# Three small loads of the second layer at the program's begin, and normed rows made, turned and copied in two halves at seven norms

## The chip, the cores and the metric

The kernel runs on the 8 cores of one Trainium2 chip, one sequence per core, with no communication between the cores. The time is that of the slowest core, in microseconds of the device. Each core has TensorE (matmuls, PE in the profile), VectorE (DVE), ScalarE (ACT), GpSimd (POOL) and SyncE (SP), which issues most transfers. TensorE runs at 1.2 or at 2.4 GHz, as the chip grants it; the profile shows the granted clock as a share of full speed (0.50 or 1.00, and a mean between them over a stretch).

## The reference

A decoder of four layers on x of shape 8 x 112 x 512 (batch, tokens, width) with a context of 375 rows. Each layer is three steps, each of which norms x and adds its result to it:

```python
x = x + _L0_attn_ref(_layernorm(x, axis=-1), ...)
x = x + _L0_xattn_ref(_layernorm(x, axis=-1), ctx_2048, mask_BxS2_bk0)
x = x + _L0_ffn_ref(_layernorm(x, axis=-1), ...)
x = x + _L1_attn_ref(_layernorm(x, axis=-1), ..., L1_attn_lq1, L1_attn_lq2, L1_attn_lk1, L1_attn_lk2)
x = x + _L1_xattn_ref(_layernorm(x, axis=-1), ctx_2048, L1_xattn_decay, ...)
...
def _layernorm(x, axis=-1, eps=1e-05):
    m = jnp.mean(x, axis=axis, keepdims=True)
    v = jnp.var(x, axis=axis, keepdims=True)
    return (x - m) / jnp.sqrt(v + eps)
```

Layer 1's attention is a differential one: its second map is weighed with lambda = exp(sum(lq1 * lk1)) - exp(sum(lq2 * lk2)) + a constant. Layer 1's cross attention sums a decaying scan over the context; the decay is one number, K = sigmoid(decay). Layer 1's feed-forward uses weights rounded to -1, 0 and 1 by their mean magnitude. Layers 2 and 3 have an attention, a cross attention and a feed-forward of other kinds (layer 2's feed-forward is x times the sum of eight factors, layer 3's is a matrix with a routed low-rank part).

## The kernel before

One program per layer in a block of its own: within a block each engine has its own list of instructions, in program order, and waits on semaphores; a block ends when all engines have ended, and SP clears the former layer's semaphores in it. The layers are counted from 0 here, so the "second layer" of the title is layer 1. A set-up block ahead of layer 0 issues the first loads: x and layer 0's weights on SP, seven constants on ScalarE's queue (lines 2755 to 2759; two count up `g.loaded`, five `g.loaded_late`).

Tokens are the 112 rows (partitions), the width of 512 is the free axis, cut in DC = 4 chunks of 128 for matmuls. All norms have the same path:

- `row_stats` (line 137, VectorE): mean and variance parts of x, right after x is updated.
- `norm_scales` (lines 124 to 126, VectorE) and `inv_root` (line 118, GpSimd): 1/sqrt(var + eps) per row.
- `norm_rows` (line 132, VectorE): one operation of 112 x 512 writes the normed rows xn, and counts `xn` up.
- `turn_rows` (line 143, TensorE): four transposes of 112 x 128 into one PSUM bank, then `xn_turned`.
- a copy by ScalarE of 128 x 448 from PSUM to xnT, then `xnT`.
- the projections (`rows_matmul`, line 156, TensorE), four chunks accumulated per output.

Before the wait for `xn` TensorE runs `keep_clock` (line 150), 5 or 10 dummy matmuls, at most norms; in layer 2's attention it runs a step of the context instead (lines 1865 and 1868).

Layer 1 mixes four strands on each engine: attention, the summary of the cross attention, the norm, and `Ternary`, which sums magnitudes of the feed-forward's weights (`abs_sums` on ScalarE line 1360, `abs_sums_dve` on VectorE line 1368) and rounds them later. ScalarE's list at the begin of layer 1 is: wait for the decay and take its Exp (line 1257), one sum of magnitudes of the up weights, copy xnT (line 1127), further sums. VectorE's list is: norm, the summary's powers of the decay (lines 1194 to 1201), the product of lq (line 1005) after a wait for lq and halves, four sums of magnitudes, then the heads of queries and keys turned (line 988). TensorE's list is: five dummy matmuls, the turn, queries and keys (lines 155 to 157), the summary's weights (1218), lambda (1081), half of the values (1087), the first scores (1095). SP's list is: decay (1183), the bias b_in, lq (974), halves (975), two pieces of the up and gate weights (1599, 1600), clears, then later loads.

```python
    def tensor(pe, summary, tern):
        keep_clock(pe, g, bank[5], 5)
        pe.wait_ge(s["xn"], 1)
        turn_rows(pe, g, xn, bank[0], s["xn_turned"])
        pe.wait_ge(g.weight_in["l1a_w"], 32)
        pe.wait_ge(s["xnT"], 1)
...
    def scalar(act, summary, tern):
        next(summary)
        tern.abs_sums(act, 1, range(1, 2))
        act.wait_ge(s["xn_turned"], 1)
```

## Time and profile before

| | us |
|---|---|
| median of 3 runs (lowest, highest) | 537.65 (536.64, 538.58) |
| the profiled execution | 538.79 |
| its slowest core's span (core 4) | 537.0 |
| the other cores' spans | 528.5 to 536.2 |
| PE busy (share of the span) | 452.6 (84%) |
| DVE busy | 305.6 (57%) |
| ACT busy | 248.0 (46%) |

The profile is of one execution, read on core 4 unless a group says otherwise. Each row of a timeline is: start in us, duration in us, engine and line, operation, output <- inputs with shapes (merged rows: x and their number), and in brackets how long the engine had been idle and what released it. "PEq" is TensorE's sequencer, which here stands for the end of a block. A busy TensorE can be one at half clock.

### The profile page before, as it was taken

What the parts mean: (1) busy time and instruction counts of PE and PEld (TensorE: products, weight loads), DVE (VectorE), ACT (ScalarE), POOL (GpSimd) and SP (SyncE); (2) the same over time, 40 slices, a digit from 0 to 9 for tenths busy, and PEclk for the clock granted to TensorE, in tenths of its full rate; (3) what the DMA queues carried; (4) which work ended last, traced back from release to release, by engine and by line L of the source; (5) the groups of instructions that cost most, each with busy time, mean ns of one, the idle gap of its engine ahead of it and who ended that gap; (6) DMA issues with size and microseconds to landing.
All of it is one profiled execution on the core that took longest, in us unless ns stands there. A gap on an engine that the chain in (4) does not pass through costs nothing. (4 is left out here: it accounts for less than half of the span.)

```text
span 537.0 us, 7599 instructions; the slowest of 8 cores (528.5 to 537.0 us)
## 1 busy us (share of the span) xinstructions
PE 452.6 (84%) x2889; PEld 271.4 (51%) x2889; DVE 305.6 (57%) x692; ACT 248.0 (46%) x414; POOL 77.6 (14%) x53
## 2 busy tenths in 40 slices
PE   2699998999997976978385778889999699888984
PEld 0164453444444852552143455666784359654852
DVE  4888999998862656688784384415520343511013
ACT  3844595657866755539973131134440005440100
POOL 0311212231300000000130000165154000000000
PEclk9999999999999995957686895999999999999899
DMA  8854000001300887059910799742780894900000
GB/s 243 271 193 126 1 4 1 7 0 41 121 1 1 278 290 298 11 114 330 324 73 1 180 269 373 277 157 79 219 233 2 269 356 152 346 34 1 0 0 18
DMA packets 13269, 76.44 MB, mean 142 GB/s; under 512 B 4561, under 2 KB 5449, under 8 KB 8336
## 3 DMA queue, kind: packets, MB, share of 16 engines
q1 hardware_dynamic: 12398, 75.62, 43.6%
q8 instruction: 23, 0.38, 0.3%
q10 hardware_dynamic: 834, 0.33, 0.3%
q14 instruction: 14, 0.11, 0.1%
HBM read 75.51 MB, written 0.43 MB: 141 GB/s over the span
## 5 line engine op out<-in xcount | busy, mean ns | idle before, releaser
L814 PE MATMUL psum<-weights,l0f_ident 128*128 128x512 bf16 x225 | 54.3, 391 | 2.5 <-DVE weights L647 2.5
L118 POOL TENSOR_TENSOR row_rstd<-row_rstd,const_mhalf 112x1 f32<-112x1 f32 x12 | 6.6, 549 | 290.4 <-DVE row_rstd L126 287.7
L892 ACT ACTIVATE l0f_signs<-weights,l0f_threshold 128x1024 bf16<-128x1024 bf16 (+1 forms) x45 | 45.6, 1098 | 2.0 <-POOL weights L587 2.0
L892 ACT ACTIVATE weights<-weights,l0f_threshold 128x1024 bf16<-128x1024 bf16 x40 | 42.5, 1144 | 5.8 <-POOL weights L587 5.8
L647 DVE TENSOR_SCALAR weights<-weights 128x1024 bf16<-128x1024 bf16 (+1 forms) x115 | 41.6, 427 | 2.7 <-PE psum L814 2.2
L587 POOL TENSOR_TENSOR weights<-weights,l0f_rscale 128x1024 bf16<-128x1024 bf16 (+1 forms) x16 | 29.6, 1847 | 92.6 <-DVE weights L647 61.1
L814 PEld LDWEIGHTS psum<-weights,l0f_ident 128*128 128x128 bf16 x225 | 22.6, 101 | 31.4 <-DVE weights L647 4.1
L1992 POOL TENSOR_TENSOR weights<-weights 128x1024 f32<-128x1024 f32 x14 | 32.7, 2351 | 39.4 <-DVE l2x_shares L1970 28.0
L814 PE MATMUL psum<-l0f_steps,l0f_ident 128*128 128x512 bf16 x105 | 27.4, 403 | 5.1 <-DVE l0f_steps L647 5.1
L805 PE MATMUL psum<-l0f_signs,l0f_half_step 128*128 128x512 bf16 x85 | 22.6, 407 | 10.7 <-ACT l0f_signs L892 10.7
L582 ACT COPY weights<-psum 128x512 bf16<-128x512 bf16 x33 | 25.5, 856 | 7.5 <-PE psum L571 7.5
L150 PE MATMUL psum<-late,ident 112*112 112x448 bf16 x61 | 14.8, 394 | 12.4 <-DVE l1a_prod L132 7.5
L658 DVE SCALAR_TENSOR_TENSOR weights<-psum,l0f_deq 128x1024 bf16<-128x1024 f32 (+1 forms) x17 | 20.1, 1188 | 6.3 <-PE psum L814 6.3
L1403 ACT ACTIVATE weights<-weights,round_bias 128x2048 bf16<-128x2048 f32 x11 | 22.0, 1998 | 2.0 <-DVE weights L1394 1.5
L156 PE MATMUL psum<-weights,l2a_xnT 128*112 128x512 f32 x40 | 21.0, 680 | 2.1 <-ACT l2a_xnT L2152 0.7
L668 DVE TENSOR_REDUCE l0f_scale<-weights 128x22 f32<-128x1408 bf16 (+2 forms) x12 | 19.2, 1601 | 4.8 <-DMA weights<-in_l0f_w 4.8
L814 PEld LDWEIGHTS psum<-l0f_steps,l0f_ident 128*128 128x128 bf16 x105 | 10.6, 103 | 19.2 <-DVE l0f_steps L647 6.5
L647 DVE TENSOR_SCALAR l0f_steps<-weights 128x1024 bf16<-128x1024 bf16 (+1 forms) x55 | 19.8, 421 | 0.1
L2098 ACT ACTIVATE l2a_bqkv<-l2a_bqkv,l2x_mx 112x375 f32<-112x375 f32 x16 | 9.6, 600 | 22.2 <-DVE l2x_mx L1967 22.2
L805 PEld LDWEIGHTS psum<-l0f_signs,l0f_half_step 128*128 128x128 bf16 x85 | 8.0, 100 | 22.6 <-issue 11.6
L1360 ACT ACTIVATE psum<-weights 128x1024 f32<-128x1024 f32 x18 | 18.4, 1023 | 1.2
L156 PE MATMUL psum<-weights,l1a_xnT 128*128 128x512 f32 (+1 forms) x24 | 14.9, 778 | 4.4 <-ACT l1a_xnT L1127 4.4
(487 smaller groups left out, 888.7 us busy)
## 6 DMA issues: line engine op xcount, KB each, us to landing
...
weights<-in_l1f_up SPq DMA_DIRECT2D x1, 3968.0 KB, 23.6
...
```

The lines of the kernel that those rows point to most:

```text
L156: ins = pe.matmul(out, lhsT[:, c, :], rhs[:, c, :], start=first and c == 0, stop=last and c == chunks - 1)
L582: act.copy(dst, src).then_inc(s["moved"], 1)
L587: eng.tensor_tensor(raw_blocks[:, at, :], raw_blocks[:, at, :], rscale_blocks[:, at].unsqueeze(2).broadcast_to([P, at.stop - at.start, BLO ...
L647: dve.tensor_scalar(step[made % SLOTS][:, 0:width_of(q)].rearrange("p (k e) -> p k e", e=BLOCK), raw_blocks[:, blocks_of(q), :], least[k], ...
L658: dve.scalar_tensor_tensor(raw_blocks[:, at, :], code_sum[q % 2][:, 0:width_of(q)].rearrange("p (k e) -> p k e", e=BLOCK), LOWEST, deq_blo ...
L668: dve.tensor_reduce(scale_blocks[:, first:last], raw_blocks[:, first:last, :], AXX, ALU.max, apply_absolute_value=True).then_inc(s["scales ...
L805: ins = pe.matmul(code_sum[q % 2][:, c:c + 512], half_step[n][:], sign[(q * len(ACT_STEPS) + n) % SIGN_SLOTS][:, c:c + 512], start=n == 0, ...
L814: ins = pe.matmul(code_sum[q % 2][:, c:c + 512], ident16[:], step[made % SLOTS][:, c:c + 512], start=False, stop=last)
L892: act.activation(sign[made % SIGN_SLOTS][:, 0:width_of(q)], raw_blocks[:, blocks_of(q), :].rearrange("p k e -> p (k e)"), ACT.Sign, bias=t ...
L1360: act.activation(self.absolute, self.raw[i][:, n * self.sw:(n + 1) * self.sw], ACT.Abs, accum_out=self.asum[:, col:col + 1]).then_inc(self ...
L1403: act.activation(self.place(i, n), self.raw[i][:, self.part(n)], ACT.Sign, bias=self.g.round_bias[:, 1:2]).then_inc(self.s["tern"], 1)
L1992: pool.tensor_tensor(total, total, term, ALU.add).then_inc(g.factor_added, 1)
```

## The change

Three loads leave SP's list of layer 1 (the decay, lq and halves) and are issued on ScalarE's queue in the set-up block, behind the seven constants; they count up `g.loaded_late`, whose full count is now 128. The waits for their own semaphores become waits for that count, and VectorE's wait for the constants in layer 0 too.

At seven norms (layer 1's attention, the three of layer 2, the three of layer 3) the normed rows are made in two operations of 112 x 256, each half is turned by TensorE into a PSUM bank of its own as soon as it is there, ScalarE copies each half after its turn, and the first user of xnT waits for the second half only before its third chunk. In layer 2's feed-forward VectorE waits for both halves before it adds the bias to x. SP's wait for `xn_turned` in layer 1 is for 2. The other norms stay as they are. Below, layer 2's cross attention and layer 3's feed-forward stand for the norms that are edited in the same way.

```diff
@@ -130,6 +130,41 @@
 def norm_rows(dve, g, b, out, ready):
     dve.tensor_scalar(out, g.x[:, b, :], g.mv[:, b, 0:1], g.rstd[:, b, :], ALU.subtract, ALU.mult).then_inc(ready, 1)
+
+
+HALF = (slice(0, 256), slice(256, 512))
+
+
+def norm_halves(dve, g, out, ready):
+
+    for h in range(2):
+        dve.tensor_scalar(out[:, HALF[h]], g.x[:, 0, HALF[h]], g.mv[:, 0, 0:1], g.rstd[:, 0, :],
+                          ALU.subtract, ALU.mult).then_inc(ready, 1)
+
+
+def turn_halves(pe, g, rows, banks, ready, done):
+
+    for h in range(2):
+        pe.wait_ge(ready, h + 1)
+        for c in range(2):
+            ins = pe.transpose(banks[h][:, c * S:(c + 1) * S], rows[:, (2 * h + c) * P:(2 * h + c + 1) * P], g.ident[0:S, 0:S])
+        ins.then_inc(done, 1)
+
+
+def copy_halves(act, out, banks, ready, done):
+
+    for h in range(2):
+        act.wait_ge(ready, h + 1)
+        act.copy(out[:, 2 * h:2 * h + 2, :], banks[h][:, 0:2 * S].rearrange("p (c t) -> p c t", c=2)).then_inc(done, 1)
+
+
+def rows_as_turned(pe, out, lhsT, rhs, turned):
+
+    for c in range(DC):
+        if c % 2 == 0:
+            pe.wait_ge(turned, c // 2 + 1)
+        ins = pe.matmul(out, lhsT[:, c, :], rhs[:, c, :], start=c == 0, stop=c == DC - 1)
+    return ins
 def row_stats(dve, g, b, ready):
@@ -719,7 +754,7 @@
             form(0)
             block_maxima(4)
             form(1)
-            dve.wait_ge(g.loaded_late, 80)
+            dve.wait_ge(g.loaded_late, 128)
             scale_sums(0)
             block_maxima(5)
             dequantized_scales(0)
@@ -947,9 +982,8 @@
     w = g.weight["l1a_w"]
     wo = L.sb("wo", [P, DC, D])
     bo = L.sb("bo", [S, D])
-    lq = L.sb("lq", [HD, 4])
+    lq, halves = g.l1_lq, g.l1_halves
     lam = L.sb("lam", [P, 4])
-    halves = L.sb("halves", [P, 2])
     bias = L.sb("bias", [P, 1])
     xn, xnT = L.sb("xn", [S, D]), L.sb("xnT", [P, DC, P])
     prod = g.l1_prod = L.sb("prod", [P, 4608])
@@ -965,14 +999,10 @@
     square, scales = pool_prod[0][:, 2048:2048 + DC * S], pool_prod[0][:, 2560:2560 + DC * S]
     mx, rs, rs2 = L.sb("mx", [P, TG]), L.sb("rs", [P, TG]), L.sb("rs2", [P, TG, 2])
     oT = L.sb("oT", [P, DC, S])
-    s = L.sems("stats small_in lam_mul lam_sum lam_exp var rstd xn xn_turned xnT proj wo_in turned "
+    s = L.sems("stats lam_mul lam_sum lam_exp var rstd xn xn_turned xnT proj wo_in turned "
                "scores shifted exps diff heads head_rows head_rows2 square square_sum scales o_out y x_done dve_link")
     g.l1_sems.update({f"attn_{key}": val for key, val in s.items()})
     bank = g.bank
-
-    def sync(sp):
-        sp.dma_start(lq[:], d["l1a_l"]).then_inc(s["small_in"], 16)
-        sp.dma_start(halves[:], d["l1a_halves"]).then_inc(s["small_in"], 16)
     def late_sync(sp):
         sp.dma_start(bo[:], d["l1a_bo"].broadcast_to([S, D])).then_inc(s["wo_in"], 16)
@@ -998,10 +1028,10 @@
         dve.memset(xnT[:].rearrange("p c (g t) -> p c g t", g=G)[:, :, :, TG:], 0.0)
         link(dve.memset(bias[:], EPS / (1.0 - LAM_INIT) ** 2))
         norm_scales(dve, link, g, s["var"], s["rstd"])
-        norm_rows(dve, g, 0, xn[:], s["xn"])
+        norm_halves(dve, g, xn, s["xn"])
         next(summary)
-        dve.wait_ge(s["small_in"], 32)
+        dve.wait_ge(g.loaded_late, 128)
         dve.tensor_tensor(lq[:, 0:2], lq[:, 0:2], lq[:, 2:4], ALU.mult).then_inc(s["lam_mul"], 1)
         tern.abs_sums_dve(dve, 1, range(4, 8))
         dve.wait_ge(s["proj"], 1)
@@ -1070,11 +1100,9 @@
     def tensor(pe, summary, tern):
         keep_clock(pe, g, bank[5], 5)
-        pe.wait_ge(s["xn"], 1)
-        turn_rows(pe, g, xn, bank[0], s["xn_turned"])
+        turn_halves(pe, g, xn, (bank[0], bank[3]), s["xn"], s["xn_turned"])
         pe.wait_ge(g.weight_in["l1a_w"], 32)
-        pe.wait_ge(s["xnT"], 1)
-        rows_matmul(pe, bank[1][:, :], xnT, w[:, :, 0:D]).then_inc(s["proj"], 1)
+        rows_as_turned(pe, bank[1][:, :], xnT, w[:, :, 0:D], s["xnT"]).then_inc(s["proj"], 1)
         rows_matmul(pe, bank[2][:, :], xnT, w[:, :, D:2 * D]).then_inc(s["proj"], 1)
         next(summary)
         pe.wait_ge(s["lam_mul"], 1)
@@ -1123,9 +1151,10 @@
     def scalar(act, summary, tern):
         next(summary)
         tern.abs_sums(act, 1, range(1, 2))
-        act.wait_ge(s["xn_turned"], 1)
-        act.copy(xnT[:].rearrange("p c (g t) -> p c g t", g=G)[:, :, :, 0:TG],
-                 bank[0][:, 0:DC * S].rearrange("p (c g t) -> p c g t", c=DC, g=G)).then_inc(s["xnT"], 1)
+        for h in range(2):
+            act.wait_ge(s["xn_turned"], h + 1)
+            act.copy(xnT[:, 2 * h:2 * h + 2].rearrange("p c (g t) -> p c g t", g=G)[:, :, :, 0:TG],
+                     bank[3 * h][:, 0:2 * S].rearrange("p (c g t) -> p c g t", c=2, g=G)).then_inc(s["xnT"], 1)
         tern.abs_sums(act, 1, (2, 3, 0))
         tern.abs_sums(act, 0, range(0, 3))
         act.wait_ge(s["lam_sum"], 1)
...
@@ -1168,19 +1197,18 @@
     win, wout = g.weight["l1x_win"], g.weight["l1x_wout"]
     b_in, b_out = g.weight["l1x_b_in"], g.l1_xn[0:1, :]
-    decay = L.sb("decay", [1, 4])
+    decay = g.l1_decay
     wsum = L.sb("wsum", [1, 1])
     back, wcol = L.sb("back", [KC, NKC]), L.sb("wcol", [KC, NKC])
     memT, midT = L.sb("memT", [P, DC]), g.l1_xnT[:, :, 0:S]
     mid_rows = g.l1_prod[:, 2176:2176 + D]
     Q = P // DC
-    s = L.sems("decay_in b_out decay_exp powers weights_col back turned_back weights weighed memT mid midT spread dve_link")
+    s = L.sems("b_out decay_exp powers weights_col back turned_back weights weighed memT mid midT spread dve_link")
     g.l1_sems.update({f"summary_{key}": val for key, val in s.items()})
     bank = g.l1_spread = g.bank[4]
     COL, BACK, MEM, MID = 0, 8, 16, 24
     def sync(sp):
-        sp.dma_start(decay[:, 0:1], d["l1x_decay"]).then_inc(s["decay_in"], 16)
         load(sp, g, d, "l1x_b_in")
     def late_sync(sp):
@@ -1253,7 +1281,7 @@
         yield
     def scalar(act):
-        act.wait_ge(s["decay_in"], 16)
+        act.wait_ge(g.loaded_late, 128)
         act.activation(decay[:, 1:2], decay[:, 0:1], ACT.Exp, scale=-1.0).then_inc(s["decay_exp"], 1)
         yield
         act.wait_ge(s["weighed"], 1)
...
@@ -1594,12 +1622,11 @@
             @block.sync
             def _(sp):
                 summary_sync(sp)
-                attn_sync(sp)
                 gate, gate_from = g.weight["l1f_gate"], d["l1f_gate"]
                 sp.dma_start(g.weight["l1f_up"][:, 0:UP_REST], d["l1f_up"][:, 0:UP_REST]).then_inc(tern_sems["up_rest"], 16)
                 sp.dma_start(gate[:, GATE_HALF:], gate_from[:, GATE_HALF:]).then_inc(g.weight_in["l1f_gate"], 16)
                 clear(sp, g.to_clear)
-                sp.wait_ge(attn_sems["xn_turned"], 1)
+                sp.wait_ge(attn_sems["xn_turned"], 2)
                 summary_late_sync(sp)
                 sp.wait_ge(attn_sems["scores"], 2)
                 attn_late_sync(sp)
...
@@ -1994,12 +2018,10 @@
     def tensor(pe):
         keep_clock(pe, g, bank[3])
-        pe.wait_ge(s["xn"], 1)
-        turn_rows(pe, g, xn, bank[0], s["xn_turned"])
+        turn_halves(pe, g, xn, (bank[0], bank[3]), s["xn"], s["xn_turned"])
         pe.wait_ge(s["small_in"], 48)
-        pe.wait_ge(s["xnT"], 1)
         for k in range(QN):
-            ins = rows_matmul(pe, bank[1][0:QP, k * S:(k + 1) * S], wdq[:, :, k * QP:(k + 1) * QP], xnT)
+            ins = rows_as_turned(pe, bank[1][0:QP, k * S:(k + 1) * S], wdq[:, :, k * QP:(k + 1) * QP], xnT, s["xnT"])
         ins.then_inc(s["queries"], 1)
         pe.wait_ge(s["qcT"], 1)
         pe.wait_ge(g.weight_in["l2x_wqr"], 16)
...
@@ -2126,8 +2147,9 @@
     def vector(dve):
         link = Link(dve, s["dve_link"])
         norm_scales(dve, link, g, s["var"], s["rstd"])
-        norm_rows(dve, g, 0, xn[:], s["xn"])
+        norm_halves(dve, g, xn, s["xn"])
         x = g.x[:, 0, :]
+        dve.wait_ge(s["xn"], 2)
         dve.wait_ge(s["bias_in"], 16)
         link(dve.tensor_tensor(x, x, bias[:], ALU.add))
         dve.wait_ge(s["y"], 1)
@@ -2141,15 +2163,12 @@
     def tensor(pe):
         keep_clock(pe, g, bank[7])
-        pe.wait_ge(s["xn"], 1)
-        turn_rows(pe, g, xn, bank[0], s["xn_turned"])
+        turn_halves(pe, g, xn, (bank[0], bank[7]), s["xn"], s["xn_turned"])
         pe.wait_ge(g.factor_added, 2 * (RANK - 1))
-        pe.wait_ge(s["xnT"], 1)
-        rows_matmul(pe, bank[4][0:S, :], xnT, g.factor[0]).then_inc(s["y"], 1)
+        rows_as_turned(pe, bank[4][0:S, :], xnT, g.factor[0], s["xnT"]).then_inc(s["y"], 1)
     def scalar(act):
-        act.wait_ge(s["xn_turned"], 1)
-        act.copy(xnT[:].rearrange("p c t -> p (c t)"), bank[0][:, 0:DC * S]).then_inc(s["xnT"], 1)
+        copy_halves(act, xnT, (bank[0], bank[7]), s["xn_turned"], s["xnT"])
     return sync, vector, gpsimd, tensor, scalar, s
...
@@ -2601,11 +2614,9 @@
     def tensor(pe):
         keep_clock(pe, g, bank[2])
-        pe.wait_ge(s["xn"], 1)
-        turn_rows(pe, g, xn, bank[0], s["xn_turned"])
+        turn_halves(pe, g, xn, (bank[0], bank[3]), s["xn"], s["xn_turned"])
         pe.wait_ge(g.weight_in["l3f_wa"], g.weight_all["l3f_wa"])
-        pe.wait_ge(s["xnT"], 1)
-        rows_matmul(pe, ROUTED[0:S, 0:E * RANK + E], xnT, wa).then_inc(s["routed"], 1)
+        rows_as_turned(pe, ROUTED[0:S, 0:E * RANK + E], xnT, wa, s["xnT"]).then_inc(s["routed"], 1)
         rows_matmul(pe, Y[0:S, :], xnT, w, last=False)
         pe.wait_ge(s["a"], 1)
         turn_rows(pe, g, a[:].rearrange("p e r -> p (e r)"), bank[0], s["a_turned"], chunks=1)
@@ -2613,8 +2624,7 @@
         pe.matmul(Y[0:S, :], aT[:], wb, start=False, stop=True).then_inc(s["y"], 1)
     def scalar(act):
-        act.wait_ge(s["xn_turned"], 1)
-        act.copy(xnT[:].rearrange("p c t -> p (c t)"), bank[0][:, 0:DC * S]).then_inc(s["xnT"], 1)
+        copy_halves(act, xnT, (bank[0], bank[3]), s["xn_turned"], s["xnT"])
         act.wait_ge(s["top"], 1)
         act.activation(q[:], ROUTED[0:S, E * RANK:E * RANK + E], ACT.Exp, bias=M[:, 0:1], accum_out=M[:, 1:2]).then_inc(s["exps"], 1)
         act.wait_ge(s["a_turned"], 1)
@@ -2708,6 +2718,9 @@
         g.late16 = ctx.enter_context(nc.sbuf_tensor("late16", [S, 4, S], BF16))
         g.early16 = ctx.enter_context(nc.sbuf_tensor("early16", [S, S], BF16))
         g.eye8, g.mhalf, g.flip = held["eye8"], held["mhalf"], held["flip"]
+        g.l1_decay = ctx.enter_context(nc.sbuf_tensor("l1_decay", [1, 4], F32))
+        g.l1_lq = ctx.enter_context(nc.sbuf_tensor("l1_lq", [16, 4], F32))
+        g.l1_halves = ctx.enter_context(nc.sbuf_tensor("l1_halves", [P, 2], F32))
         g.round_bias = ctx.enter_context(nc.sbuf_tensor("round_bias", [P, 2], F32))
@@ -2757,6 +2770,9 @@
                     act.dma_start(held[name][:], d[f"c_{name}"]).then_inc(g.loaded, 16)
                 for name in ("ones", "late", "eye8", "early", "flip"):
                     act.dma_start(held[name][:], d[f"c_{name}"]).then_inc(g.loaded_late, 16)
+                act.dma_start(g.l1_decay[:, 0:1], d["l1x_decay"]).then_inc(g.loaded_late, 16)
+                act.dma_start(g.l1_lq[:], d["l1a_l"]).then_inc(g.loaded_late, 16)
+                act.dma_start(g.l1_halves[:], d["l1a_halves"]).then_inc(g.loaded_late, 16)
             @block.vector
             def _(dve):
```

## Rows read from the trace of the kernel before

**Rows 1.** Cores: us from first to last instruction, mean granted clock.
```profile
core 0: 536.2 us, clock 0.909
...
core 4: 537.0 us, clock 0.919
core 5: 528.9 us, clock 0.920
```

**Rows 2.** Timeline (start, duration, work), layer 1's first norm, core 4.
```profile
202.40 0.55 DVE L132 TENSOR_SCALAR l1a_xn<-x_rows,row_mv,row_rstd 112x512 f32<-112x512 f32 x1 [0.67 <-POOL row_rstd L118]
...
203.00 1.01 PE L143 MATMUL psum<-const_ident,l1a_xn 112*128 112x112 f32 x4 [0.17 <-DVE l1a_xn L132]
...
206.63 0.20 ACT L1257 ACTIVATE l1s_decay<-l1s_decay 1x1 f32<-1x1 f32 x1 [8.79 <-DMA l1s_decay<-in_l1x_decay]
...
208.42 4.61 PE L156 MATMUL psum<-weights,l1a_xnT 128*128 128x512 f32 x5 [4.41 <-ACT l1a_xnT L1127]
```

**Rows 3.** Timelines of TensorE, projections on cores 0 and 5, scores on core 5.
```profile
206.91 2.04 PE L156 MATMUL psum<-weights,l1a_xnT 128*128 128x512 f32 x2 [4.06 <-ACT l1a_xnT L1127]
...
204.93 3.75 PE L156 MATMUL psum<-weights,l1a_xnT 128*128 128x512 f32 x4 [2.16 <-ACT l1a_xnT L1127]
...
217.00 1.15 PE L1095 MATMUL psum<-l1a_prod 16*32 16x32 f32 x112
```

**Rows 4.** Timelines of VectorE: row statistics around layer 1's attention, core 4, then 5.
```profile
198.50 0.69 DVE L137 BATCH_NORM_STATS2 row_six<-x_rows 112x6 f32<-112x512 f32 x1
...
252.70 0.69 DVE L137 BATCH_NORM_STATS2 row_six<-x_rows 112x6 f32<-112x512 f32 x1
...
197.26 0.69 DVE L137 BATCH_NORM_STATS2 row_six<-x_rows 112x6 f32<-112x512 f32 x1
...
247.62 0.69 DVE L137 BATCH_NORM_STATS2 row_six<-x_rows 112x6 f32<-112x512 f32 x1
```

**Rows 5.** Timeline, core 4: VectorE behind its summary chain, and the first scores.
```profile
209.94 4.58 DVE L1368 TENSOR_REDUCE l1t_asum<-weights 128x1 f32<-128x1024 f32 x4
...
218.60 1.95 DVE L988 STREAM_TRANSPOSE l1a_prod<-psum 128x1024 f32<-128x1024 f32 x1 [1.46 <-PE psum L156]
...
221.37 1.15 PE L1095 MATMUL psum<-l1a_prod 16*32 16x32 f32 x112
```

**Rows 6.** Windows, core 4: us, busy per engine, granted clock, DMA share, GB/s.
```profile
213.00:216.00 3.00, 3.00 (x7) 1.25 (x6) 2.35 (x3) 2.37 (x5) 0.00 (x0) 0.74 0.00 0
```

**Rows 7.** Timeline of SP and DMA issues (KB, us to landing): the up weights.
```profile
175.12 0.37 SPq L624 DMA_DIRECT2D weights<-in_l1f_up  x1
...
weights<-in_l1f_up SPq DMA_DIRECT2D x1, 3968.0 KB, 23.6
```

**Rows 8.** Timeline, core 4: the norm of layer 2's cross attention.
```profile
336.29 0.15 DVE L126 TENSOR_SCALAR row_rstd<-row_mv 112x1 f32<-112x1 f32 x1
...
337.11 0.55 DVE L132 TENSOR_SCALAR l2a_xn<-x_rows,row_mv,row_rstd 112x512 f32<-112x512 f32 x1 [0.66 <-POOL row_rstd L118]
...
337.71 0.60 PE L143 MATMUL psum<-const_ident,l2a_xn 112*128 112x112 f32 x4 [0.91 <-DVE l2a_xn L132]
338.35 0.53 ACT L2080 COPY l2a_xnT<-psum 128x448 f32<-128x448 f32 x1 [2.93 <-PE psum L143]
...
339.03 1.75 PE L156 MATMUL psum<-l2a_xnT,l2x_wdq 128*96 128x112 f32 x16 [0.71 <-ACT l2a_xnT L2080]
340.81 0.34 ACT L2082 COPY l2x_qcT<-psum 96x224 f32<-96x224 f32 x1 [1.93 <-PE psum L156]
```

**Rows 9.** Timeline, core 4: layer 2's attention, VectorE's first sum.
```profile
305.26 0.69 DVE L1697 TENSOR_TENSOR l2a_qk<-psum,l2a_bqkv 112x512 f32<-112x512 f32 x1 [7.71 <-DMA l2a_bo<-in_l2a_bo]
```

**Rows 10.** Timeline, core 4: the set-up block's end and layer 0's begin.
```profile
3.59 0.46 ACTq L2759 DMA_DIRECT2D const_flip<-in_c_flip  x1
...
5.20 1.28 ACT L895 ACT_TABLE_LOAD   x1 [5.20 <-PEq L2744]
...
11.39 1.22 DVE L668 TENSOR_REDUCE l0f_scale<-weights 128x16 f32<-128x1024 bf16 x1 [2.08 <-DMA weights<-in_l0f_w]
```

**Rows 11.** Windows, core 4, behind the norm of layer 3's cross attention: clock 0.60.
```profile
493.00:500.00 7.00, 5.88 (x29) 5.70 (x30) 0.35 (x1) 0.53 (x1) 0.00 (x0) 0.60 0.01 2
```

46 lines of the change are left out of this document (18 added, 28 removed).

## Prediction

> **What bounds the kernel now.** I read the cores first. The time is that of the slowest core, core 4 with 537.0 us; the profiled execution took 538.79 us, so 1.8 us lie around its span. Core 0 is close behind, core 5 is 8 us faster on the same program [rows 1]. So the question is what core 4 loses, and whether the change touches that. I then read the timeline around each of the seven norms, since a norm stands between two stages: TensorE has nothing of the old stage left, and VectorE's scaling, TensorE's turn, ScalarE's copy and the first matmul follow one another.
>
> At the second layer's first norm something else is in the way. TensorE has turned the rows at 204.01, but ScalarE's copy doesn't follow: ScalarE stands at the Exp of the decay, which waited 8.79 us for its load and ran at 206.63, then a sum of magnitudes, then the copy. The first projection starts at 208.42, after 4.41 us in which TensorE was idle [rows 2]. The reader should see that the load of 4 bytes ends last, not the norm. On core 5 the same idle time is 2.16 us, on core 0 it is 4.06 [rows 3]. From the row statistics before the norm to those after the attention core 4 needs 54.20 us and core 5 50.36 [rows 4]: the core whose load came 2.25 us sooner is 3.84 us shorter. That is the best evidence that this wait is on the path, and that it costs more than itself.
>
> The rest of that cost is TensorE's clock. Core 4 needs 12.95 us from the first projection to the first scores, core 5 12.07 [rows 3, 5]. The granted clock of core 4 is half (1.2 GHz) until 214.5, where 0.74 is the mean of 213 to 216 [rows 6]: 6.1 us after the projection began. At half rate half of the time is lost, so the stretch is 9.9 us plus half of the slow part; core 5 with 12.07 must have been slow for 4.3 us. The engine had done five dummy matmuls and the turn, and then nothing for 4.41 or 2.16 us.
>
> **The change, part by part.** *The loads.* Decay, lq and halves are issued by ScalarE in the set-up block, and SP issues three loads less in layer 1, so what follows there on its queue (two parts of the up and gate weights) leaves about 1 us sooner. Exp and the sum of magnitudes now run while the rows are normed; the sum needs the up weights, issued at 175.12 (its landing is 23.6 us later, 198.7 [rows 7]), so they hold nothing. With a whole copy (0.53) behind 204.01 the projection would start at 204.7, a gain of 3.7.
>
> *The halves there.* VectorE's scaling takes 0.55 for 512 columns and 0.15 for an operation of one column, so a half takes about 0.35, and TensorE can begin 0.2 sooner. At half clock four turns took 1.01 with 0.39 for one, so 0.2 for each further one; two take 0.6 instead of 1.01. A copy of 224 columns takes 0.34 against 0.53 for 448 [rows 2, 8]. That gives 202.40 + 0.35 + 0.05 + 0.6 + 0.05 + 0.34 + 0.15 = 203.95 for the first matmul: 0.75 more, 4.45 in all. The second half comes about 0.35 behind, and the first two chunks' matmuls last longer.
>
> *The clock there.* TensorE's idle time before the projections shrinks to about 0.4 us. No row shows how long the half clock then lasts: 6.1 us as on core 4 is one end, none at all the other. I take 3, since a shorter idle time went with a shorter slow part (4.41 with 6.1, 2.16 with 4.3). The stretch is then 9.9 + 1.5 = 11.4, and the scores begin at 203.95 + 11.4 = 215.4 instead of 221.37: **6.0 us**, between 4.5 (slow part 6.1) and 6.5. The upper end is set by VectorE, the next one late: from the Exp to the end of its summary chain it needs 3.1, then four sums of magnitudes 4.58, then two turns of heads of 1.95 each [rows 2, 5]; 203.1 + 3.1 + 4.6 + 3.9 = 214.7.
>
> *The six other norms.* At the second layer-2 norm the chain is plain: scaling at 337.11, turn at 337.71, copy at 338.35, first matmul at 339.03, 1.92 in all [rows 8]. With halves at full clock: 0.35 + 0.05, two turns 0.37 (four take 0.60, one 0.26, so 0.11 for each further), 0.04, copy 0.34, 0.15: 1.30. The second half's copy ends 0.35 later, while two chunks of two instructions at 0.11 last 0.44. **0.6 us** each. I count this for layer 2's cross attention and feed-forward and the three norms of layer 3: five, 3.0, of which I take off 0.1 for a turn that can stand behind dummy matmuls: **2.9 us**. At the first layer-2 norm core 4's VectorE waits for the load of bo until 305.26, 5 us after the projection began [rows 9], later than the projection's end; the earlier projection is worth nothing there. On a core where bo lands in time 0.6.
>
> The trace prices a split by the one-column row: 0.15 us more on VectorE, and on ScalarE two copies of 0.34 for one of 0.53, 0.15 more [rows 8]. The Trainium skill (VectorE: DVE Perf Modes, "The TRN2 errata — SBUF-src ops pay a fixed extra latency per instruction") says that one large tile pays the fixed time once and many small tiles pay it each, and advises tiles of at least 512 elements. By that rule the change loses at each norm, by the trace only where nothing runs beside the second half; I made it the second rival.
>
> *New costs.* The three issues lengthen the set-up block: ScalarE's last one ends at 4.05 and takes 0.46, so now 5.4, while the block ended at about 5.2 with VectorE as the last. Everyone starts up to 0.7 us later. Cover: VectorE waits 2.08 us for the second piece of weights at 11.39, a transfer that SP issued inside the block and that isn't moved [rows 10]. I take 0; without that wait it is 0.7. VectorE's wait for eight loads stands behind that reduction in its order and hence behind the landing; what is queued behind it (the block sums) doesn't feel it. In layer 2's feed-forward VectorE waits for its own second half before the bias is added; the sum of bias and x is wanted only after the projection. ScalarE gets one wait and one copy more per norm and has nothing else due. TensorE's turn into a second bank (3, 5 or 7) comes before that bank's next use.
>
> **Sum.** Core 4: 537.0 - 6.0 - 2.9 = 528.1. Core 0 gains 5.6 at the load (its idle time was 0.35 shorter) and 3.5 at the norms: 536.2 - 9.1 = 527.1. Core 5: 217.00 - 197.26 = 19.7 us to the scores becomes 215.4 - 198.50 = 16.9; 528.9 - 2.8 - 3.5 = 522.6. Core 4 stays the slowest. 538.79 - 8.9 = 529.9 for the profiled execution; the median of the three runs is 1.14 lower: **528.8 us**.
>
> **The rivals.**
> 1. *The clock decides more than the waits.* Core 4 lost 2.8 us (7 us at a mean clock of 0.60) behind the norm of layer 3's cross attention [rows 11], where TensorE stands still around the norm. Shorter idle time there may spare this. Core 4 would end at 525.3, and core 0 with 527.1 sets the time: 1.0 less, 0.5 less if the projections run at full clock at once, and 2.5 less where core 0's loss is spared too. About 526.
> 2. *Splitting only costs.* If the first projections need their four chunks at once (because the next turn of the same engine, or a wait, takes the place), each norm pays 0.15 + 0.15. The forecast's 0.75 and 2.9 vanish and 7 x 0.3 = 2.1 come on top: a gain of 5.25 - 2.1 = 3.2 is left, 534.5. Against it: the transposed rows of one chunk are all that a matmul reads. With the halves worth nothing and costing nothing it is 537.65 - 5.25 = 532.4.
> 3. *The early load doesn't shorten the attention*, as ScalarE's and VectorE's sums of magnitudes or the weights end last anyway. Then only the norms remain: 537.65 - 2.9 = 534.8. Rows 4 speak against it.
> 4. *Slower.* Half clock behind the norms. The place is each of the five late norms, the price 2.8 us as in rows 11. One more such stretch on the slowest core gives 531.6, three 537.2; from the fourth on the kernel is slower than before, 540.0. The starts of all these stages move, and the rows differ from core to core for the same code; but the change shortens TensorE's idle times and lengthens none.
>
> **How the numbers follow.** Forecast 0.56; rival 1 0.16; rival 2 0.12 (in both its forms); rival 3 0.08; one to three slow stretches more 0.05; rival 4 0.03. A measurement of this kernel tells about 0.3%, 1.6 us, from no change. Faster: all but rival 4 and the worst of the last but one: 0.92; same 0.05; slower 0.03. The range goes from 525.0 (rival 1 with its parts together, and a little) to 533.5 (the forecast with the slow part at 6.1, one slow stretch more, or halves worth nothing): it leaves out the full rival 2, rivals 3 and 4.
>
> **What would show it.** Right: ScalarE's Exp of the decay runs within 0.5 us of the layer-1 block's begin; the first projection starts about 5.5 us after the row statistics (9.92 before) with under 1 us idle; attention takes about 48 us on every core; scaling appears as two operations of about 0.35, and scaling to first matmul takes 1.3 instead of 1.92; core 4's first sum in layer 2's attention still waits for bo. Wrong: a wait of ScalarE for the up weights, VectorE idle behind its turn of heads while the stretch to the scores stays at 12 us or more, matmuls of the third chunk waiting for the second copy, or the start of layer 0's signs 0.7 later with the end of layer 0 as well.

## The result, and the profile after

The kernel after takes **528.91 us** (median of 4 runs, 528.72 to 529.79), the kernel before 538.02 (4 runs): ratio **0.9838**, 95% interval 0.9815 to 0.986. The forecast was 528.8. Ratios compare only executions in which no group of cores ran at a lowered clock, and since for e1 to e4 and e9 to e12 there were hardly any of these (2 of 15 and 3 of 29 for the kernel before), I read from those eight kernels stages of single cores, not times.

The cores of the kernel after, from first to last instruction:

```profile
core 0: 528.0 us, clock 0.918
...
core 3: 522.7 us, clock 0.928
core 4: 525.3 us, clock 0.921
```

Core 4 [rows 1] is no longer the slowest; core 0 is, and in the other runs core 6, 0 and 1 with 526.9, 527.2 and 527.0. In the profiled executions the spread has shrunk from 8.5 to 5.3 us (5.0 to 6.2 in the other three). Layer 1's norm, core 0, in the timeline of the kernel after (rows 2 of before):

```profile
197.26 0.69 DVE L172 BATCH_NORM_STATS2 row_six<-x_rows 112x6 f32<-112x512 f32 x1
...
199.56 0.20 ACT L1285 ACTIVATE l_decay<-l_decay 1x1 f32<-1x1 f32 x1 [2.96 <-PEq L630]
...
201.17 0.73 DVE L141 TENSOR_SCALAR l1a_xn<-x_rows,row_mv,row_rstd 112x256 f32<-112x256 f32 x2 [0.67 <-POOL row_rstd L118]
...
202.31 0.72 ACT L1156 COPY l1a_xnT<-psum 128x224 f32<-128x224 f32 x2 [1.51 <-PE psum L150]
...
202.80 5.10 PE L166 MATMUL psum<-weights,l1a_xnT 128*128 128x512 f32 x8 [0.15 <-ACT l1a_xnT L1156]
...
207.73 3.60 PE L191 MATMUL psum<-weights,l1a_xnT 128*128 128x512 f32 x8
...
214.14 1.15 PE L1123 MATMUL psum<-l1a_prod 16*32 16x32 f32 x112
```

The Exp of the decay runs at once, 2.30 us after the row statistics on every core (5.9 to 8.2 before). Its idle time of 2.96 us is the change of block and was a part of the 8.79 before, too: the load itself cost ScalarE 3.6 to 5.9 us. TensorE's idle time ahead of the projections is 0.15 us instead of 4.06 [rows 3], they begin 5.54 us after the row statistics, the scores 16.88 (22.46 before on this core, 22.87 on core 4). The first eight projection instructions take 5.10 us, the second eight 3.60: the clock rises within the first eight. Windows of core 0 (us, busy per engine, granted clock, DMA share, GB/s), beside rows 6:

```profile
199.00:202.00 3.00, 2.42 (x7) 1.24 (x8) 1.25 (x8) 1.24 (x3) 0.55 (x1) 0.50 1.12 334
202.00:205.00 3.00, 2.85 (x7) 1.47 (x6) 2.69 (x8) 2.58 (x5) 0.00 (x0) 0.50 0.95 306
205.00:208.00 3.00, 3.00 (x7) 1.24 (x6) 3.00 (x3) 0.31 (x2) 0.00 (x0) 0.89 0.96 289
```

With 0.89 for 205 to 208 it was half until 205.7, 2.9 us into the projections (6.1 before on core 4). It had fallen before the norm: the first window has 0.50 throughout, and on all cores of both kernels the half clock begins 0.9 to 2.4 us after the row statistics, while TensorE stands still at the end of the block. So the gap ahead of the projections decides when it ends, not that it begins.

A wait that the prediction did not have stands a little later on the same core:

```profile
199.85 0.33 SPq L1626 DMA_DIRECT2D weights<-in_l1f_up  x1
...
209.63 1.03 ACT L1388 ACTIVATE psum<-weights 128x1024 f32<-128x1024 f32 x1 [4.32 <-DMA weights<-in_l1f_up]
...
221.04 0.40 PE L1404 MATMUL psum<-l1t_asum,const_ones 128*128 128x16 f32 x2 [1.88 <-ACT psum L1388]
...
247.25 0.69 DVE L172 BATCH_NORM_STATS2 row_six<-x_rows 112x6 f32<-112x512 f32 x1
```

ScalarE waits 4.32 us for the small first part of the up weights (128 KB, issued by SP only in this block), and TensorE 1.88 for ScalarE's last sum. Five of the eight cores have such a wait of ScalarE (0.34 to 4.32). Attention takes 49.99 us on cores 0 and 4, and 47.15 to 48.30 on the others (50.35 to 54.45 before, rows 4). What cores 0 and 4 have in common is not this wait but the clock. TensorE's clock is half a second time within the attention, on every core. Windows of core 0, then of core 3:

```profile
238.00:242.00 4.00, 3.46 (x10) 0.64 (x10) 3.81 (x5) 3.85 (x5) 0.00 (x0) 0.50 1.11 369
242.00:246.00 4.00, 3.79 (x9) 1.61 (x9) 3.88 (x4) 3.90 (x3) 0.00 (x0) 0.85 0.99 369
...
238.00:242.00 4.00, 3.55 (x10) 1.24 (x7) 3.81 (x5) 3.83 (x5) 0.00 (x0) 0.79 0.91 299
```

From these means the half clock lasts until 243.2 on core 0 and until 239.7 on core 3; core 4, with 0.75 for 242 to 246, is half until 244. That is 46 us after the row statistics on cores 0 and 4, and 42 to 43 on the six others. Core 4 has no wait of TensorE for ScalarE here and is as long as core 0; core 3 has one of 1.21 us and takes 47.41.

The norm of layer 2's cross attention, core 0 (rows 8):

```profile
332.00 0.74 DVE L141 TENSOR_SCALAR l2a_xn<-x_rows,row_mv,row_rstd 112x256 f32<-112x256 f32 x2 [0.66 <-POOL row_rstd L118]
332.47 0.73 PE L150 MATMUL psum<-const_ident,l2a_xn 112*128 112x112 f32 x4 [0.78 <-DVE l2a_xn L141]
332.92 0.67 ACT L158 COPY l2a_xnT<-psum 128x224 f32<-128x224 f32 x2 [2.61 <-PE psum L150]
333.41 1.27 PE L166 MATMUL psum<-l2a_xnT,l2x_wdq 128*96 128x112 f32 x11 [0.20 <-ACT l2a_xnT L158]
```

The last row shows 11 of the 16 matmuls; all of them take 1.75 us, as before. From scaling to first matmul 1.41 us, before 1.92; a half scaling takes 0.41, a whole one 0.55.

### The profile page after: what moved, and what is told of

The parts are those of the page before. It is cut to its first block and busy times, and to the rows that moved or that the text cites. A ratio compares the mean times of both kernels' runs of the same rounds, so it can differ in the third digit from the quotient of the medians.

```text
span 528.0 us, 7600 instructions; the slowest of 8 cores (522.7 to 528.0 us)
## 1 busy us (share of the span) xinstructions
PE 449.3 (85%) x2877; PEld 271.2 (51%) x2889; DVE 306.8 (58%) x699; ACT 248.9 (47%) x421; POOL 77.6 (15%) x53
## 5 line engine op out<-in xcount | busy, mean ns | idle before, releaser
L849 PE MATMUL psum<-weights,l0f_ident 128*128 128x512 bf16 x219 | 51.6, 379 | 1.2 <-DVE weights L682 0.9
L840 PE MATMUL psum<-l0f_signs,l0f_half_step 128*128 128x512 bf16 x83 | 23.2, 422 | 11.8 <-ACT l0f_signs L927 11.7
L703 DVE TENSOR_REDUCE l0f_scale<-weights 128x22 f32<-128x1408 bf16 (+2 forms) x12 | 19.2, 1602 | 5.3 <-DMA weights<-in_l0f_w 3.7
L849 PEld LDWEIGHTS psum<-l0f_steps,l0f_ident 128*128 128x128 bf16 x105 | 10.6, 103 | 18.1 <-DVE l0f_steps L682 5.4
L840 PE MATMUL psum<-weights,l0f_half_step 128*128 128x512 bf16 x78 | 18.3, 379 | 0.2 <-issue 0.2
L185 PEld LDWEIGHTS psum<-late,ident 112*112 112x112 bf16 x61 | 8.4, 143 | 19.5 <-issue 9.0
## 6 DMA issues: line engine op xcount, KB each, us to landing
weights<-in_l2f_factors SPq DMA_DIRECT2D x8, 1024.0 KB, 11.4
```

The source lines that it names most:

```text
L185: pe.matmul(bank[0:S, 0:4 * S], g.ident16[0:S, 0:S], g.late16[:], start=True, stop=True)
L703: dve.tensor_reduce(scale_blocks[:, first:last], raw_blocks[:, first:last, :], AXX, ALU.max, apply_absolute_value=True).then_inc(s["scales ...
L840: ins = pe.matmul(code_sum[q % 2][:, c:c + 512], half_step[n][:], sign[(q * len(ACT_STEPS) + n) % SIGN_SLOTS][:, c:c + 512], start=n == 0, ...
L849: ins = pe.matmul(code_sum[q % 2][:, c:c + 512], ident16[:], step[made % SLOTS][:, c:c + 512], start=False, stop=last)
```

## The experiments

**1. The loads alone.** e1 and e5 are the same kernel: the kernel before, and

```
-        sp.dma_start(decay[:, 0:1], d["l1x_decay"]).then_inc(s["decay_in"], 16)
...
+                act.dma_start(g.l1_decay[:, 0:1], d["l1x_decay"]).then_inc(g.loaded_late, 16)
```

with lq and halves in the same way; no norm is split.

> The kernel before with the three loads at the program's begin and nothing else; all seven norms whole. My theory (loads and halves each pay, nearly additively): the first projection of layer 1 starts about 6.2 us after the row statistics (5.54 with the halves, 9.9 before), attention takes 48 to 50.5 us, the late norms take 1.92 from scaling to first matmul again: 531.9 us (531.2 to 532.6). If splitting only costs (rival 2), this kernel is the fastest of all: about 526.8, 2.1 below the kernel after. If the early load doesn't shorten the attention (rival 3): 535 or more.

> The kernel before with the three loads early, on another chip. In the first run of it TensorE's first projection came 6.2 us after the row statistics on every core, yet the scores only 18.4 to 19.2 (16.55 to 17.1 in the kernel after, whose projection starts 0.7 sooner). If the halves in layer 1 shorten the slow part of TensorE's clock by some 2 us beside their 0.7, that repeats here: 531.5 to 533 us. If it was that chip, the scores come about 17.6 after the row statistics and the time is about 531.

Measured: e5 535.0 us (538.51 before, measured beside it), ratio 0.9949 (0.9919 to 0.998). The first projection comes 6.2 us after the row statistics on all 16 cores of both runs, the scores 17.5 to 19.2 (median 18.8). My 531.9 was 3 us too low, and the 531.5 to 533 of e5 missed too. The record gives e1 and e5 the same chip number; that the late scores are not one chip's is shown by e10 in part 4, which has them on another. The ratio of e1 (1.0143, 1.0038 to 1.0248) is left open. The timeline of core 3 of e5 (the last row shows 60 of the 112 matmuls):

```profile
197.77 0.69 DVE L137 BATCH_NORM_STATS2 row_six<-x_rows 112x6 f32<-112x512 f32 x1
...
203.31 0.53 ACT L1122 COPY l1a_xnT<-psum 128x448 f32<-128x448 f32 x1 [2.01 <-PE psum L143]
203.99 9.68 PE L156 MATMUL psum<-weights,l1a_xnT 128*128 128x512 f32 x16 [0.71 <-ACT l1a_xnT L1122]
...
216.48 0.70 PE L1090 MATMUL psum<-l1a_prod 16*32 16x32 f32 x60
```

Its windows (columns as above):

```profile
204.00:206.00 2.00, 2.00 (x3) 0.97 (x4) 1.90 (x5) 1.91 (x4) 0.00 (x0) 0.50 0.85 231
206.00:208.00 2.00, 2.00 (x4) 0.84 (x3) 2.00 (x3) 0.54 (x3) 0.00 (x0) 0.50 1.01 314
208.00:210.00 2.00, 2.00 (x4) 0.72 (x3) 1.79 (x2) 1.89 (x4) 0.00 (x0) 0.71 1.08 360
```

All sixteen projection instructions take 9.68 us (8.53 in the kernel after): with an idle time of 0.71 instead of 0.15 us the half clock lasts 5.2 us into them instead of 2.9.

**2. The halves alone.** e2 and e6 are the kernel after with the three loads back on SP's queue in layer 1 (the edit above the other way round).

> The kernel after with the three small loads back in layer 1, so halves at seven norms alone. My theory: five late norms gain 0.5 each, measured as 1.41 against 1.92 from scaling to first matmul, layer 2's attention 0.3 on some cores; in layer 1 ScalarE's Exp still waits for the decay load, so only 0.2 from the smaller first copy: 535.2 us (534.6 to 536.0), ScalarE's wait for the decay again 7 to 9 us and attention 50.4 to 54.4. If splitting only costs: 540.1. If the loads are worth nothing and the halves carry the whole change: 529.

> The halves alone, the small loads still in layer 1, on another chip. The late norms have gained 0.5 each (0.4 before layer 3's attention) in the first run: 2.4. With up to 1 us at the second layer's attention: 535 us (534.4 to 535.9). If the halves also spare a slow part of the clock behind the late norms, less than 534.

Measured: e6 535.35 us, ratio 0.9947 (0.992 to 0.9974), as expected (e2 0.9908, 0.9822 to 0.9993). From row statistics to row statistics, the best cores of before, halves alone and after: layer 2's cross attention 81.91, 81.39, 81.40; its feed-forward 8.24, 7.72, 7.72; layer 3's attention 65.55, 65.17, 65.17; its cross attention 28.05, 27.54, 27.54. The Exp waits again, here on core 1 of e6:

```profile
202.96 0.20 ACT L1291 ACTIVATE l1s_decay<-l1s_decay 1x1 f32<-1x1 f32 x1 [6.80 <-DMA l1s_decay<-in_l1x_decay]
```

So loads 2.7 us, halves 2.9, and both 8.7: about 3 us come only when both are there. Each of the three gains is known to 1.2 to 1.6 us, so the 3 could be 1 or 5; the place is clearer. Attention in layer 1, median of eight cores: 53.2 before, 50.1 with the loads (e5), 52.6 with the halves (e6), 47.6 with both. That is 3.1, 0.6 and 5.6 us, 1.9 of them only together.

**3. The clock without the wait.** e3 and e12 are the kernel before and

```
         turn_rows(pe, g, xn, bank[0], s["xn_turned"])
+        keep_clock(pe, g, bank[5], 10)
         pe.wait_ge(g.weight_in["l1a_w"], 32)
```

> The kernel before, with ten dummy matmuls on TensorE between the turn of the rows and the first projection of layer 1, in the gap in which TensorE waits for the copy; no wait is removed. If the clock behind the idle time is a cost of its own, the projection starts as late as before (9.9 us after the row statistics), but at full clock sooner: from projection to scores 10.8 instead of 12.95 us on core 4, where VectorE's sums and turns become the bound; 535.9 us (535.4 to 536.6). If only the wait costs and the clock behind it does not, or the dummies don't raise it: 12.95 stays, 538.0.

> The kernel before with ten dummy matmuls in the gap in which TensorE waits for the decay's chain, on another chip. In the first run of it the projection started 8.5 to 9.9 us after the row statistics, as late as before, and the scores 9.7 to 11.1 us behind it instead of 11.7 to 13.0; attention took 47.4 to 50.9 us instead of 50.4 to 54.5. So the clock alone is worth some 2 us to the scores and up to 3 by the stage's end: 534.9 us (534.2 to 536.2), ratio 0.994. If the time doesn't follow: 538.

Timeline of e3, core 0:

```profile
197.90 0.69 DVE L137 BATCH_NORM_STATS2 row_six<-x_rows 112x6 f32<-112x512 f32 x1
...
203.21 3.89 PE L150 MATMUL psum<-late,ident 112*112 112x448 bf16 x10
206.04 0.20 ACT L1258 ACTIVATE l1s_decay<-l1s_decay 1x1 f32<-1x1 f32 x1 [8.81 <-DMA l1s_decay<-in_l1x_decay]
...
207.84 7.10 PE L156 MATMUL psum<-weights,l1a_xnT 128*128 128x512 f32 x16 [0.75 <-ACT l1a_xnT L1128]
...
217.75 1.15 PE L1096 MATMUL psum<-l1a_prod 16*32 16x32 f32 x112
```

The sixteen projection instructions of the kernel before, core 4, in TensorE's timeline:

```profile
208.42 10.14 PE L156 MATMUL psum<-weights,l1a_xnT 128*128 128x512 f32 x16 [4.41 <-ACT l1a_xnT L1127]
```

The load is as late as ever and the projection starts 9.94 us after the row statistics, but it takes 7.10 us instead of 10.14, and the scores begin 9.9 us behind its start. On the eight cores of both runs with full clock that stretch is 9.8 to 9.9 us (10.8 to 11.5 on the others), before 11.7 to 13.0; attention takes 47.4 to 51.7, before 50.4 to 54.5. So useless work in the gap gives some 2.6 us of the wait's cost back at the scores; that part is the clock. It also bears out the prediction's 9.9 us for a stretch without half clock. The gain in time stays open: the ratios are 1.0134 (1.009 to 1.0177) and 0.9929 (0.9854 to 1.0004).

**4. Is it the clock that the halves spare in layer 1?** e9 is the kernel with the loads alone, and the same line with 2 instead of 10 in the 0.71 us gap. e10 is the kernel after with layer 1's norm whole:

```
-        norm_halves(dve, g, xn, s["xn"])
+        norm_rows(dve, g, 0, xn[:], s["xn"])
```

and turn and copy there as before.

> The kernel with the early loads alone (535.0 us, ratio 0.995), and between the turn of the rows and the first projection of layer 1 two dummy matmuls in the 0.71 us in which TensorE waits for the whole copy. All norms stay whole, and the projection starts as late (6.2 us after the row statistics, or 0.1 later). With early loads alone the scores came 17.5 to 19.2 us after the row statistics, in the kernel after 16.5 to 17.1. If it is the clock that makes the halves in layer 1 worth more than the 0.7 by which they start the projection sooner, the dummies give most of it: scores at 17.2 to 17.6 and 532.6 us (531.6 to 533.6). If the halves pay in another way (VectorE's start, the first chunks), the scores stay at 18.4 to 19.2 and the time at 535.

> The kernel after with the norm of layer 1 whole again, the six others in halves. By my first accounting the halves there are worth 0.75 us: 529.7. By what the two single edits have shown (early loads alone gain 2.7 us, halves alone 2.8, both 8.7) they are worth some 3 us once the loads are early: 532 us (531.2 to 532.8), with the projection at 6.2 and the scores at 18.4 to 19.2 us after the row statistics.

e9, core 1:

```profile
198.70 0.69 DVE L137 BATCH_NORM_STATS2 row_six<-x_rows 112x6 f32<-112x512 f32 x1
...
204.00 0.95 PE L150 MATMUL psum<-late,ident 112*112 112x448 bf16 x2
204.92 8.49 PE L156 MATMUL psum<-weights,l1a_xnT 128*128 128x512 f32 x16
...
216.22 1.15 PE L1091 MATMUL psum<-l1a_prod 16*32 16x32 f32 x112
```

The projection starts as late as without them (6.22), but its sixteen instructions take 8.49 us, and the scores come 17.2 and 17.5 us after the row statistics on the two cores with full clock (18.0 to 18.3 on the six others, whose clock is about 0.81 behind the half-clock stretch). In e10 the projection starts at 6.2 and the scores come at 18.7 to 19.1 on all eight cores, with the late stages at 7.72, 65.17 and 27.54 at best. Both stretches are as expected: halves in layer 1 are worth 2 us to the scores (18.8 to 16.8), of which two dummy matmuls give 1.4. Neither time can be read (e9 0.9957, 0.9873 to 1.004; e10 has no ratio).

Over all kernels the picture is the same. Where the gap ahead of the projections is 0.15 us (after, e4, e7, e11: 32 cores) the half clock ends 7.7 to 9.3 us after the row statistics, where dummies fill it (e9) at 8.2 to 9.0, where it is 0.71 us (e1, e5, e10: 24 cores) at 11.2 to 12.4 with two exceptions (9.1 and 10.7), and in the kernel before at 11.4 to 16.0. e4 belongs to the first group although its scaling is whole: what counts is the gap, not the split.

**5. Which part of the split pays.** e4, the kernel after with

```
+    dve.tensor_scalar(out[:], g.x[:, 0, :], g.mv[:, 0, 0:1], g.rstd[:, 0, :], ALU.subtract, ALU.mult).then_inc(ready, 2)
```

in norm_halves instead of the loop.

> The kernel after, with VectorE's scaling whole again at the seven norms (0.55 instead of 0.41 for the first half); turn and copy stay in halves. My theory: the first matmul of each norm comes 0.14 later, 0.55 + 0.05 + turn and copy: 1.55 from scaling to first matmul; 529.7 us (529.2 to 530.0). Rival: the split of the scaling carries most of the gain of the halves, as the turn's second half otherwise runs without a gap and the copies queue: 531.

Layer 2's feed-forward takes 7.93 us instead of 7.73 (8.24 before), layer 3's cross attention 27.75 instead of 27.54 (28.05), layer 3's attention 65.17 as with split scaling. So of 0.5 us the split of the scaling gives 0.2, and once nothing; the rest is the turn and the copy. (e4 has no ratio in time.) At the norm of layer 2's cross attention, core 7, the first matmul comes 1.59 us behind the scaling:

```profile
332.56 0.55 DVE L140 TENSOR_SCALAR l2a_xn<-x_rows,row_mv,row_rstd 112x512 f32<-112x512 f32 x1 [0.73 <-POOL row_rstd L118]
...
334.15 2.06 PE L164 MATMUL psum<-l2a_xnT,l2x_wdq 128*96 128x112 f32 x16 [0.30 <-ACT l2a_xnT L156]
```

**6. The new wait, and a faster version.** e7 is the kernel after and

```
-        tern.abs_sums(act, 1, (2, 3, 0))
+        tern.abs_sums(act, 1, (2, 3))
         tern.abs_sums(act, 0, range(0, 3))
+        tern.abs_sums(act, 1, range(0, 1))
```

> The kernel after, with ScalarE's sum over part 0 of the up weights behind the three sums over the gate weights instead of ahead of them. Its small piece lands 9.7 us after its issue on core 0, where ScalarE waited 4.3 us for it and TensorE's sum of the sums 1.9 us for ScalarE, and attention took 49.99 us against 47.2 to 48.3 on five other cores. If that wait is on the path on the slowest core: no wait over 0.5 us, sum of the sums without a wait, attention at most 48.3 on cores like core 0, and 527.8 us (527.0 to 528.6). Rival: the time behind it is set by TensorE's clock and by the weights, and the order of sums changes nothing: 528.9.

529.41 us, ratio 0.9831 (0.9789 to 0.9872), not to be told from 0.9838, as the rival of the expectation had it. The wait is gone: TensorE waits at most 0.5 us for the sum of the sums, and attention takes 45.93 to 48.73 us. The 48.73 is core 4, the only one here whose second half-clock stretch is of the long kind (until 45.3 us after the row statistics, on the others 41.8 to 43.4). Without it the mean is 46.9 us against 47.5 on the six such cores of the kernel after, so the wait is worth some 0.6 us, no more than the cores differ among themselves. What is late next is seen on core 5:

```profile
228.72 0.43 SPq L101 DMA_DIRECT2D weights<-in_l1f_down  x1
...
252.46 1.22 DVE L1397 TENSOR_REDUCE l1t_asum<-weights 128x1 f32<-128x1024 f32 x1 [4.58 <-DMA weights<-in_l1f_down]
```

VectorE's sum over the down weights stands ahead of the last addition of layer 1's summary. That sum starts 23.7 us after their issue. They come too late on five of eight cores (0.39 to 4.58 us; in the kernel after on two, 1.61 and 0.39; before on one, 0.11). The stage behind the attention takes 12.04 us there instead of 7.37.

e8 adds three edits to that one: `keep_clock(pe, g, bank[4], 10)` behind layer 0's last product, VectorE's four sums around its turns of heads, and a semaphore of its own for bo.

```
-        tern.abs_sums_dve(dve, 1, range(4, 8))
+        tern.abs_sums_dve(dve, 1, range(4, 5))
         dve.wait_ge(s["proj"], 1)
         turn_heads(dve, 1, qT).then_inc(s["turned"], 1)
+        tern.abs_sums_dve(dve, 1, range(5, 6))
         dve.wait_ge(s["proj"], 2)
         turn_heads(dve, 2, kT).then_inc(s["turned"], 1)
         next(summary)
+        tern.abs_sums_dve(dve, 1, range(6, 8))
```

> The kernel after, with four edits: the sum over up part 0 last, ten dummy matmuls on TensorE behind layer 0's last product, VectorE's four sums of magnitudes in layer 1 spread around its two turns of heads instead of ahead of both, and the load of bo in layer 2's attention on a semaphore of its own, waited for where it is added. If TensorE's half clock at the projections (5.10 and 3.60 us for eight instructions each, one at half and one at full clock) and VectorE's sums are what bounds the stretch to the scores, they begin 15.3 us after the row statistics instead of 16.9, and with 1 us from the up piece on the slowest core and 1 us where bo landed late: 525.8 us (524.8 to 527.2). If the dummies don't hold the clock over the block's end, the order alone gives nothing: 527.5.

528.68 us, ratio 0.9841 (0.9807 to 0.9875): nothing gained. Core 4, where the clock held:

```profile
202.89 3.67 PE L166 MATMUL psum<-weights,l1a_xnT 128*128 128x512 f32 x8 [0.20 <-ACT l1a_xnT L1159]
...
212.80 1.15 PE L1126 MATMUL psum<-l1a_prod 16*32 16x32 f32 x112
...
214.24 1.03 ACT L1392 ACTIVATE psum<-weights 128x1024 f32<-128x1024 f32 x1 [1.54 <-DMA weights<-in_l1f_gate]
...
219.43 0.40 PE L1408 MATMUL psum<-l1t_asum,const_ones 128*128 128x16 f32 x2 [2.03 <-ACT psum L1392]
```

On cores 4 and 7 the clock stayed full through the projections and the scores came 15.2 us after the row statistics, as hoped; on the other six the clock fell all the same, 4.2 to 5.5 us after the row statistics. Where it held, the gain turned into a wait of TensorE: ScalarE's sums over the gate weights wait for the second gate load, and attention ends at 46.9 and 46.7 us, as on the others. Behind it, layer 3's attention took 66.5 us and more on seven cores, 65.17 on one (65.17 or 65.18 on four in the kernel after): such stages give and take 3 us from run to run (the last section has what tells them apart). The semaphore for bo did its part: layer 2's attention takes at most 38.6 us on every core, against 40.6 in the kernel after and 40.1 in e7. No version beat the kernel after.

**7. The issues in the set-up block.** e11 is the kernel after with the three small loads issued three times (into a spare tile), and waits for 224.

> The kernel after with six more small loads on ScalarE's queue in the set-up block, and VectorE's wait for all of them. The block ends some 2 us later. VectorE's wait for the second piece of weights was 2.08 us before and 0.96 after, with layer 0's end where it was; if that wait is the cover of the three issues, another 2 us of issues use up the 0.96 that is left and the rest shows: row statistics behind layer 0 at 198.2 to 198.6 instead of 196.4 to 197.7, and 529.9 us (529.2 to 530.6). If the set-up block is not on the path at all: 528.9; if each issue costs its own time, so that the three of the change have cost 1 us too: 530.9.

The row statistics behind layer 0 come at 205.9 to 208.2, on average 9.8 us later than in the kernel after (196.4 to 197.7). ScalarE's issues, core 1:

```profile
6.21 0.40 ACTq L2777 DMA_DIRECT2D l_spareload<-in_l1x_decay  x1
...
7.59 5.85 ACTq L2780 DMA_DIRECT2D l_spareload<-in_l1x_decay  x1
13.47 1.27 ACTq L2781 DMA_DIRECT2D l_spareload<-in_l1a_l  x1
```

The dose was too large for the planned reading: thirteen issues took 0.3 to 1.1 us each, the fourteenth 5.85 (4.9 to 7.3 on the eight cores). None of the three theories had that; what holds it up was not tried. It still tells something of the cover. ScalarE's last issue ends 10.6 us later than in the kernel after (mean of the cores, 16.5 against 5.9), the row statistics come 9.8 later, so some 0.8 us were covered, which fits the 0.96 that was left. The cover in the kernel after, core 0:

```profile
5.30 0.54 ACTq L2775 DMA_DIRECT2D l_halves<-in_l1a_halves  x1
...
6.26 1.28 ACT L930 ACT_TABLE_LOAD   x1 [6.26 <-PEq L2757]
...
10.90 1.22 DVE L703 TENSOR_REDUCE l0f_scale<-weights 128x16 f32<-128x1024 bf16 x1 [0.96 <-DMA weights<-in_l0f_w]
```

## Why the prediction was right where it was, and wrong elsewhere

- **What bounds (the decay load ends last): shown.** With the loads alone ScalarE's Exp comes 3.6 to 5.9 us sooner, the first projection at 6.2 instead of 7.7 to 10.0 us after the row statistics, and the kernel gains 2.7 us.
- **What the loads and the halves are worth: the split was wrong.** The first projection at 5.45 (5.54 measured) and its 0.75 from the halves (0.7) were right. But the prediction gave the clock's gain to the loads, "with a whole copy a gain of 3.7" and a slow part of 3 us, 5.25 us in all. With a whole copy the slow part is 5.2 us, and the loads alone are worth 2.7. Halves in layer 1 give 2 us at the scores (part 4) and not 0.75.
- **The clock: slow part of 3 us, stretch 11.4, scores at 16.9: right as numbers** (2.9, 11.3 and 16.88 on core 0; scores 16.55 to 17.10 on all cores), by luck in part. The 3 was a choice, on the ground that a shorter idle time went with a shorter slow part (4.41 with 6.1, 2.16 with 4.3). That trend doesn't hold: 0.71 us goes with 5.2, longer than 2.16 with 4.3. It comes from counting from the projection's start, which itself moves. Counted from the row statistics the half clock ended at 16.0 us on core 4 and 12.0 on core 5; with the loads alone it still ends at 11.2 to 12.4 on nearly every core, and only with the gap at 0.15 at 7.8 to 8.9. That half clock behind the idle time is a cost of its own is shown by parts 3 and 4.
- **"So they hold nothing": wrong.** The step named the up weights issued at 175.12 and missed that part 0 is a second, small transfer. The wait of ScalarE for them, which the prediction itself had named as a sign of being wrong, is there on five cores, and TensorE waits up to 1.88 us for ScalarE. Taking it away gave some 0.6 us in the attention (part 6). "Attention about 48 us on every core" held on six; it took 49.99 on two. On these the second half-clock stretch lasts 3 us longer than on the others, and so on core 0 a gain of 5.6 us at the scores became 4.5 by the stage's end. What makes it last was not tried.
- **The late norms, 0.6 each: 0.5, and 0.4 at layer 3's attention.** Scaling to first matmul went from 1.92 to 1.41, not 1.30; of the difference of 0.11 a half scaling (0.41, not 0.35) is 0.06. Five together 2.4 instead of 2.9. The Trainium skill (VectorE: DVE Perf Modes, "The TRN2 errata — SBUF-src ops pay a fixed extra latency per instruction") says that every instruction pays a fixed time again, and the trace agrees: two halves cost 0.19 more than one whole (0.74 against 0.55). Its advice of tiles of at least 512 doesn't follow here, since two engines wait for the first half; rival 2 fell with that.
- **Layer 2's attention: VectorE still waits for bo (the output bias) on core 4, as foreseen** (5.37 us, 7.71 before), and on six of the seven others. But "worth nothing there" wasn't so in this execution: bo came sooner on core 4, whose stage gained 1.15 us, and later on core 0, whose stage lost 2.9 (there the mean clock fell as well, from 0.82 to 0.75).
- **The set-up block: cover right, size a little off.** The block ended 0.6 us later on core 4, which the prediction had in view (0.7), and 1.1 later on average. The wait for the second piece shrank from 2.08 to 1.12 on core 4 (1.64 to 0.96 on core 0), and layer 0 ends on average at 197.2 against 197.5.
- **"Core 4 stays the slowest": wrong.** Which core is slowest changes with each run. Core 4 gained 11.7 us, core 0 8.2: beside the steps above core 4 got 2.0 back in layer 3's cross attention (29.17 instead of 31.17) and 1.7 in layer 1's feed-forward, core 0 gained 5.0 in layer 2's cross attention. The change shortens these stages by 0.5 at most. The rest is TensorE's clock: its mean in core 0's layer-2 cross attention was 0.94 and is 1.00, in core 4's layer-3 cross attention 0.89 and is 0.94, in its layer-1 feed-forward 0.675 and is 0.707. The stage of core 0 before, then after, as windows:

```profile
331.62:417.98 86.36, 81.35 (x465) 56.38 (x464) 26.76 (x57) 25.62 (x65) 33.28 (x15) 0.94 0.49 147
...
330.24:411.64 81.40, 76.85 (x465) 54.02 (x464) 26.87 (x58) 25.73 (x66) 33.26 (x15) 1.00 0.50 155
```

- **The sum.** That 528.8 met 528.91 is in part luck: 2.4 at the late norms for 2.9 and 4.5 in core 0's attention for 5.6 were made good by clock that came back elsewhere and that the forecast did not count.
- **The rivals.** Rival 2 and rival 3 are refuted by parts 1 and 2. Rival 1 holds in small: core 4 did get a part of its slow stretch of rows 11 back, and core 0 did set the time, but at 528.0, not 527.1. Rival 4's stretches come and go in every kernel and add up to nothing that shows in the median.
